# Start of a sandwich layer (attention and factored ffn) on eight cores: the last row of wqkv spread by TensorE, wo and residual loads moved later, the exponent's bound ranked first

## The chip, the cores and the metric

The kernel runs on all 8 cores of one Trainium2 chip. Each core takes 2 of the 16 sequences and shares nothing with the others but the chip's memory. The metric is the device time in microseconds of the slowest core.

## The reference

For x of 16 x 2048 x 1024 the layer computes two steps, each "x plus a layer norm of something computed from a layer norm of x":

```python
x = x + layernorm(attn(layernorm(x), Wq, bq, Wk, bk, Wv, bv, Wo, bo))
x = x + layernorm(ffn(layernorm(x), G1_R, G2_R, G1_I, G2_I, bias_real, bias_imag))
# attn: 16 heads of 64, 4 key/value heads, rotary q and k, causal softmax(q k / 8) v, then Wo
# ffn:  W_real, W_imag (512 x 512) = einsum('abcd,cefg->abefdg', G1, G2);
#       out_real = xr @ W_real.T - xi @ W_imag.T + b_r;  out_imag = xr @ W_imag.T + xi @ W_real.T + b_i
```

## The kernel before, in words

Each core works through 32 tiles of 128 tokens (16 for each of its two sequences); g is the tile. A tile goes through these steps, which are also the names in the order lists:

- `load` x (512 KB), `st1`, `ag1`, `ep1`, `r1`, `n1` and `xb`: layer norm, normalized x in bf16. `xp` and `xc` turn it for the first three tiles through TensorE, `xtd` for the later ones by a transposing DMA.
- `qkv`: three products of 512 columns (thirds nb = 0, 1, 2; the first holds k and v). `rot` (VectorE, two instructions into pa and pb) and `rotp` (GpSimd, two subtractions) make the rotary q and k; `vc` copies v. `kp`, `kc`, `qp`, `qc` turn q and k of the first two tiles, `ktd` and `qtd` the rest.
- The bound: softmax needs no running maximum, since a bound on the scores is subtracted. `sq` (ScalarE) sums squares of q and k, `nt` (TensorE) turns them, `bmax`, `krun`, `bprod` (VectorE), `bsq` (GpSimd) and `cb` (VectorE) make the bias. The exponential of tile g, and its first score `s`, stand behind `cb(g)`.
- `s` (two heads of scores), `exp` (ScalarE), `mask` (GpSimd), `av` (four small products), `rec` and `norm` (VectorE), `ctd` (transposing DMA), `wo` (two products), `we`, `r2`, `x1` (adds the residual `xr`, loaded again from memory).
- The second layer norm (`x1b`, `x1d`), `ffn` (two products with the unfolded weights), `fe`, `x2`, `y`, and the store `yo`.

The layer norm's 1024th column is folded away: column 1023 of xb is set to 1, row 1023 of the weights holds the bias, and the true last row of the weights is subtracted from all other rows. For wqkv this is `sub` (VectorE, L963, three instructions for each third), whose second operand is the last row, present on all partitions in ctxt; for the ffn weights it is `fsub` (L975, four instructions) after the two casts into x1t (L944). The ffn weights are made at the start by 128 small products (L788), copied out by ScalarE and VectorE.

Who works when: `plan()` simulates the five engines with a duration for every step and writes one order list for each engine. VectorE, GpSimd and SP pick, whenever they are free in this simulation, the ready step with the lowest rank (second entry of a row in `side`; so `cb` at 2 is behind `rot` at 1). The compiled program follows these lists in order on each engine, with semaphores for what each step needs; a step whose input is late holds up what is behind it. Times at which the first weights and x tiles land are assumed (`done["wqd", nb]`).

TensorE works in two modes. In mode 64 a dense product is cut in two halves of 64 rows, and two products run side by side on the lower and the upper rows (`d` events, L774, shapes 64x512); scores work in the same mode. In mode 0 it does whole 128-row products (`f` events, L774, shapes 128x512), the `av` products and transposes. The knobs `look`, `early` and `full` steer when it leaves mode 64 and when a new product begins on the upper rows. `warm` events are products whose result nobody reads, in the last tile, where TensorE waits.

The start's loads: SP issues x(0), x(1), tables and small things (hardware queue). GpSimd issues eye, g1, the last row of wqkv sent to all 128 partitions (ctxt, L1286), six pieces of wqkv (L1289, two for a third, cast to bf16 on the way), and in its order list before `rotp(0, 0)` bo (L1298) and the two halves of wo (L1300). `xr(0)` (L1471) and loads 2 to 4 (L1464) wait for the thirds of wqkv.

## Time and profile before

| | |
|---|---|
| time, 3 runs | 833.89 us median, 832.08 to 834.46 |
| the profiled execution | 835.77 us, span of its slowest core 834.2 |
| spans of the cores | 824.5 to 834.2 us, granted clock 0.968 to 0.987 |
| busy: TensorE, VectorE, ScalarE, GpSimd | 758.1, 590.8, 621.6, 507.2 us |
| moved by DMA | 92.64 MB, 111 GB/s on the mean |

The profile is one execution on its slowest core. PE is TensorE, PEld its weight loads, DVE is VectorE, ACT ScalarE, POOL GpSimd, SP the SyncE; a trailing q is the engine's queue of DMA issues and waits. The granted clock is TensorE's, as a share of 2.4 GHz. Rows of merged instructions carry the start of the first and the time from there to the end of the last.

### The profile page before, as it was taken

The page shows a single profiled execution, that of the slowest core. Times are in us where ns is not written, and L with a number is a line of the kernel's source. Part 1 is how long each engine was busy: PE and PEld are TensorE (multiplying, and loading weights), DVE is VectorE, ACT ScalarE, POOL GpSimd, SP SyncE. Part 2 cuts the span into 40 slices and gives each one's busy share as a digit, 9 for nine tenths or more (in the row PEclk, how much of TensorE's full clock was granted, in tenths as well). Part 3 has the DMA queues.
Part 4 walks back from the last instruction along what each step waited for, and adds up shares of the span by engine and source line. Part 5 has one row for each costly group of instructions (what it writes and reads, how often), then busy time and mean ns, then how long its engine had stood idle before and what let it go on. Part 6 is the DMA issues. An engine that isn't in the chain of part 4 may idle for free.

```text
span 834.2 us, 27243 instructions; the slowest of 8 cores (824.5 to 834.2 us)
## 1 busy us (share of the span) xinstructions
PE 758.1 (91%) x9173; PEld 413.5 (50%) x9173; DVE 590.8 (71%) x1352; ACT 621.6 (75%) x683; POOL 507.2 (61%) x752
## 2 busy tenths in 40 slices
PE   2388998999998999999999999989999999998994
PEld 2134454555554555554555655545555555554541
DVE  6687698777667778658677998866776576774643
ACT  2005565998887999989896666879999999998910
POOL 5379597874467665556558689765754545453422
PEclk9788899999999999999999999999999999999987
DMA  8973667755444545336436577553443333242201
GB/s 163 203 160 69 139 128 161 139 137 115 113 91 91 131 105 119 94 83 134 120 105 109 130 164 142 153 104 80 107 105 79 92 82 94 65 115 78 65 27 50
DMA packets 155782, 92.64 MB, mean 111 GB/s; under 512 B 138432, under 2 KB 141664, under 8 KB 155648
## 3 DMA queue, kind: packets, MB, share of 16 engines
q1 hardware_dynamic: 150912, 84.70, 43.5%
q0 software_dynamic: 4736, 6.21, 4.9%
q8 instruction: 77, 1.26, 0.6%
q14 instruction: 57, 0.47, 0.2%
HBM read 46.11 MB, written 16.78 MB: 75 GB/s over the span
## 4 chain that ended last, share of the span: by engine, by line
PE 58%; issue 9%; DVE 9%; DMA 9%; POOL 8%; ACT 4%; SPq 2%; DVEq 0%; POOLq 0%; ACTq 0%
PE dn_ps L774 32%; PE dn_ps L903 12%; PE s_ps L881 12%; DMA xf<-x 5%; ACT e_s L1269 3%; POOL rot L1343 3%; DMA wqkv_s<-wqkv 2%; DVE st L947 2%; DVE x1f L1145 1%; POOL e_s L1351 1%; DVE pb L1054 1%; DMA ctxt<-ctxs 1%; POOL xb L1316 1%; PE dn_ps L864 1%; DVE pa L1052 1%
## 5 line engine op out<-in xcount | busy, mean ns | idle before, releaser
L1269 ACT ACTIVATE e_s<-s_ps,cbias 128x1024 bf16<-128x1024 f32 x544 | 566.3, 1117 | 107.4 <-PE s_ps L881 105.7
L774 PE MATMUL dn_ps<-wqkv_s,xt_s 64*128 64x512 bf16 (+1 forms) x1427 | 305.5, 385 | 16.6 <-DVE wqkv_s L963 13.4
L774 PE MATMUL dn_ps<-wo_s,ctxt 64*128 64x512 bf16 (+1 forms) x910 | 228.6, 382 | 2.0 <-DMA ctxt<-ctxs 0.7
L881 PE MATMUL s_ps<-qt_s,kt_s 64*128 64x512 bf16 x1088 | 211.2, 384 | 7.0 <-ACT e_s L1269 4.9
L774 PE MATMUL dn_ps<-wffn_s,x1t 64*128 64x512 bf16 (+1 forms) x960 | 211.0, 386 | 1.0 <-DVE x1f L1117 0.4
L903 PEld LDWEIGHTS dn_ps<-v_s,e_s 128*128 128x128 bf16 x4180 | 146.8, 98 | 82.9 <-issue 80.7
L903 PE MATMUL dn_ps<-v_s,e_s 128*128 128x65 bf16 x4180 | 171.8, 195 | 14.2 <-DVE pb L1054 3.9
L774 PEld LDWEIGHTS dn_ps<-wqkv_s,xt_s 64*128 64x128 bf16 (+1 forms) x1427 | 109.8, 96 | 87.7 <-issue 29.6
L1343 POOL TENSOR_TENSOR rot<-pa,pb 128x256 bf16<-128x256 f32 (+1 forms) x96 | 73.2, 763 | 74.2 <-DVE pb L1054 73.7
L1351 POOL TENSOR_SCALAR_AFFINE_SELECT e_s<-e_s 128x512 bf16<-128x512 bf16 x128 | 85.0, 688 | 49.3 <-ACT e_s L1269 49.3
L881 PEld LDWEIGHTS s_ps<-qt_s,kt_s 64*128 64x128 bf16 x1088 | 60.6, 93 | 89.9 <-issue 70.2
L774 PEld LDWEIGHTS dn_ps<-wo_s,ctxt 64*128 64x128 bf16 (+1 forms) x910 | 80.6, 95 | 45.0 <-issue 12.0
L774 PEld LDWEIGHTS dn_ps<-wffn_s,x1t 64*128 64x128 bf16 (+1 forms) x960 | 73.1, 96 | 49.9 <-issue 14.8
L947 DVE BATCH_NORM_STATS2 st<-x1f 128x6 f32<-128x512 f32 x128 | 85.5, 682 | 3.1
L1343 POOL TENSOR_TENSOR rot<-pb,pa 128x256 bf16<-128x256 f32 (+1 forms) x96 | 76.9, 801 | 0.0
L1172 DVE COPY fo<-dn_ps 128x512 f32<-128x512 f32 x62 | 42.3, 686 | 48.6 <-PE dn_ps L774 48.5
L1242 ACT ACTIVATE sqs<-rot 128x1024 bf16<-128x1024 bf16 x32 | 33.8, 1057 | 56.5 <-POOL rot L1343 56.5
L1052 DVE TENSOR_TENSOR pa<-dn_ps,cos_s 128x512 f32<-128x512 f32 (+1 forms) x91 | 53.8, 591 | 20.4 <-PE dn_ps L774 20.0
L1117 DVE TENSOR_TENSOR x1f<-dn_ps,bob 128x512 f32<-128x512 f32 x60 | 40.8, 681 | 27.4 <-PE dn_ps L774 26.9
L1145 DVE SCALAR_TENSOR_TENSOR x1f<-x1f,rs,xr 128x1024 f32<-128x1024 f32 x32 | 46.7, 1458 | 17.9 <-POOL rs L1374 17.9
L947 DVE BATCH_NORM_STATS2 st<-xf 128x6 f32<-128x512 f32 x64 | 42.5, 677 | 22.2 <-DMA xf<-x 22.0
L1388 POOL TENSOR_TENSOR rs<-ve,power 128x1 f32<-128x1 f32 x32 | 17.6, 550 | 61.3 <-DVE ve L950 61.0
(97 smaller groups left out, 764.8 us busy)
## 6 DMA issues: line engine op xcount, KB each, us to landing
xf<-x SPq DMA_DIRECT2D x32, 512.0 KB, 5.0
xr<-x SPq DMA_DIRECT2D x32, 512.0 KB, 4.2
y<-x1f SPq DMA_DIRECT2D x31, 512.0 KB, 3.1
...
wo_s<-wo POOLq DMA_DIRECT2D x2, 1024.0 KB, 23.6
...
ctxt<-ctxs SPq DMA_TRANSPOSE x31, 3.4
```

The source lines that it names most:

```text
L774: mm = t.matmul(f32_of(job), src, w[rows, m * width + nb * 512:m * width + (nb + 1) * 512], start=start, stop=stop, tile_position=(at, 0))
L881: mm = t.matmul(ps[:, o + 512 * b:o + 512 * b + 512], ktv[rows, H, kv_slot(g, blk)], qt[g % QT_BUFS][rows, 4 * H * 128:(4 * H + 4) * 128], ...
L903: mm = t.matmul(ps[:, o + h * 65:o + (h + 1) * 65], esb[:, es + h * 128:es + (h + 1) * 128], vsb[:, at:at + 65], start=(idx == 0 and h == ...
L947: v.bn_stats(out=dst[:, 6 * nb:6 * nb + 6], in_=src[:, 512 * nb:512 * nb + 512]).then_inc(out_sem, 1)
L1052: v.tensor_tensor(out=bass.AP(pa[q % 3], 0, [[512, 128], [64, w], [2, 32], [1, 2]]), in0=src, in1=bass.AP(cost, i * 32, [[512, 128], [0, w ...
L1117: v.tensor_tensor(out=x1f[g % X1_BUFS][:, cs], in0=f32_of(("wo", g, nb)), in1=bob[:, cs], op=ALU.add).then_inc(v_we, 1)
L1145: v.scalar_tensor_tensor(out=x1f[g % X1_BUFS][:], in0=x1f[g % X1_BUFS][:], scalar=rs2[g % 2][:, 0:1], in1=xr[g % R_BUFS][:], op0=ALU.mult, ...
L1172: v.tensor_copy(out=fo[:, 512 * nb:512 * nb + 512], in_=f32_of(("ffn", g, nb))).then_inc(v_fe, 1)
L1242: a.activation(out=sqs[:], in_=rot[g % 2][:, 0:1024], func=AF.Square, accum_out=qkp[g % 2][:, 0:1]).then_inc(a_sq, 1)
L1269: a.activation(out=bass.AP(esb, ea, [[E_WIDTH, 128], [eb - ea, 2], [1, 512]]), in_=bass.AP(ps, o, [[2048, 128], [512, 2], [1, 512]]), func ...
L1343: op = p.tensor_tensor(out=out, in0=in0, in1=in1, op=ALU.subtract)
L1351: p.affine_select(out=esb[:, es:es + 512], in_=esb[:, es:es + 512], pattern=[[0, 4], [1, 128]], compare_op=ALU.is_ge, fill=zero, base=0, c ...
```

## The change

Four things are edited, and the order lists change with them.

1. The last row of wqkv is no longer sent to all partitions by DMA. Two small DMAs bring it into one partition of ctxs; TensorE multiplies it by a column of ones (three products of one row and 512 columns, ahead of the ffn weight products), and ScalarE copies the results to ctxt. `sub` waits for these copies in place of the DMA.
2. bo and wo are issued before `rotp(1, 1)` instead of `rotp(0, 0)`; `xr(0)` waits for `cb(0)` instead of the last third of wqkv.
3. `fsub` becomes ready with `cb(0)` instead of `st1(2, 1)`.
4. `bmax`, `krun`, `bprod`, `cb` and `bsq` get rank -1, ahead of all else on their engines.

In the plan, moreover: the assumed landing times and early DMA times are longer, TensorE is taken at half speed up to 48 us, the first three thirds are whole 128-row products, ten warm products follow `qkv(0, 1)`, and the knobs are look 300, early 4, full 0 (500, 1, 1 before).

```diff
-WARM = (4, 3, 34, 3)
+COLD = 48000
+WARM = (4, 3, 34, 3, 10)
...
-    kn = dict(look=500, early=1, full=1, q=0.0, w=4.2, f=6.2)
+    kn = dict(look=300, early=4, full=0, q=0.0, w=4.2, f=6.2)
...
-        "bmax": ("DVE", 2, 340, 423, tiles, lambda g: (("nt" if g < PE_NORM else "nr2", g), old("bprod", g - 1))),
+        "bmax": ("DVE", -1, 340, 423, tiles, lambda g: (("nt" if g < PE_NORM else "nr2", g), old("bprod", g - 1))),
...
-        "fsub": ("DVE", 6, 1160, 1250, [(k,) for k in range(4)], lambda k: (("st1", 2, 1),)),
+        "fsub": ("DVE", 6, 1160, 1250, [(k,) for k in range(4)], lambda k: (("cb", 0),)),
...
-        "bsq": ("POOL", 1, 530, 560, tiles, lambda g: (("bprod", g), old("cb", g - 1))),
+        "bsq": ("POOL", -1, 530, 560, tiles, lambda g: (("bprod", g), old("cb", g - 1))),
...
-        "xr": ("SP", 4, 420, 4000, tiles, lambda g: (("wqd", 2), old("x1", g - R_BUFS))),
+        "xr": ("SP", 4, 420, 4000, tiles, lambda g: (("cb", 0), old("x1", g - R_BUFS))),
...
-        done["wqd", nb] = 21000.0 + 6000.0 * nb
+        done["wqd", nb] = 21000.0 + 8500.0 * nb
-    done["x", 1] = 8000.0
+    done["x", 1] = 9500.0
...
+                if name in ("load", "xr") and t < 62000:
+                    dur = 9500
...
-            tail = a_next == n_avs and not parked and lane[64] is None and (lane[0] is None or not lane[0][64])
+            tail = (a_next == n_avs or pos["qkv"] <= 3) and not parked and lane[64] is None and (lane[0] is None or not lane[0][64])
...
-                end = t + (PE_FULL if act == "f" else PE_MM)
+                end = t + (PE_FULL if act == "f" else PE_MM) * (2 if t < COLD else 1)
...
+                        if w["job"] == ("qkv", 0, 1):
+                            order["PE"].append(("warm", WARM[4]))
...
             t.wait_ge(s_g1, 16 * 2)
+            t.wait_ge(s_wl, 16 * 2)
+            t.wait_ge(v_set, 7)
+            for nb in range(3):
+                t.matmul(dn_ps[:, nb * 512:(nb + 1) * 512], bass.AP(vsb, 64, [[KV_SLOTS * 260, 1], [0, 128]]),
+                         ctxs[nb // 2][0:1, nb % 2 * 512:nb % 2 * 512 + 512], start=True, stop=True).then_inc(p_wl, 1)
...
-                        t.matmul(s_ps[:, 0:512], eyeb[:], wo[:, 0:512], start=True, stop=True)
+                        t.matmul(s_ps[:, 0:512], eyeb[:], bass.AP(eyeb, 0, [[128, 128], [0, 4], [1, 128]]),
+                                 start=True, stop=True)
...
-                    if unmet(s_wl, 16):
-                        v.wait_ge(s_wl, 16)
+                    if unmet(a_wl, 3):
+                        v.wait_ge(a_wl, 3)
...
+            for nb in range(3):
+                a.wait_ge(p_wl, nb + 1)
+                a.activation(out=ctxt[:, nb * 512:(nb + 1) * 512], in_=dn_ps[:, nb * 512:(nb + 1) * 512],
+                             func=AF.Copy).then_inc(a_wl, 1)
...
-            p.dma_start(out=ctxt[:, 0:1536], in_=bass.AP(wlast_t, 0, [[0, 128], [1, 1536]])).then_inc(s_wl, 16)
+            p.dma_start(out=ctxs[0][0:1, 0:1024], in_=bass.AP(wlast_t, 0, [[1536, 1], [1, 1024]])).then_inc(s_wl, 16)
+            p.dma_start(out=ctxs[1][0:1, 0:512], in_=bass.AP(wlast_t, 1024, [[1536, 1], [1, 512]])).then_inc(s_wl, 16)
...
-                if ev == ("rotp", 0, 0):
+                if ev == ("rotp", 1, 1):
                     p.dma_start(out=bob[:], in_=bass.AP(bo_t, 0, [[0, 128], [1, 1024]])).then_inc(s_bo, 16)
...
-                    if unmet(s_wq[2], 16 * 2):
-                        s.wait_ge(s_wq[2], 16 * 2)
+                    if g == 0:
+                        if unmet(v_cb, 1):
+                            s.wait_ge(v_cb, 1)
```

`krun`, `bprod` and `cb` are edited as `bmax` is.

## Rows read from the trace of the kernel before

**Rows 1.** the page's busy time, share and instructions by engine:
```profile
PE 758.1 (91%) x9173; PEld 413.5 (50%) x9173; DVE 590.8 (71%) x1352; ACT 621.6 (75%) x683; POOL 507.2 (61%) x752
```

**Rows 2.** stretches: busy us (instructions) by engine, granted clock, DMA share, GB/s:
```profile
45.00:50.00 5.00, 4.81 (x41) 2.41 (x39) 3.16 (x6) 0.00 (x0) 4.59 (x4) 0.86 1.08 181
...
60.00:70.00 10.00, 8.16 (x60) 3.28 (x60) 8.26 (x26) 3.84 (x9) 8.23 (x13) 0.83 0.54 113
70.00:80.00 10.00, 9.02 (x98) 4.22 (x94) 8.13 (x23) 6.08 (x7) 10.00 (x17) 1.00 0.03 8
80.00:100.00 20.00, 17.01 (x139) 8.97 (x141) 11.64 (x33) 9.89 (x16) 11.04 (x17) 0.74 0.63 136
...
600.00:700.00 100.00, 98.21 (x1331) 55.16 (x1328) 67.02 (x150) 92.80 (x102) 54.22 (x81) 1.00 0.35 86
```

**Rows 3.** timeline, 20 to 48 us: start, duration, instruction, idle time before it:
```profile
24.31 3.57 PE L774 MATMUL dn_ps<-wqkv_s,xt_s 128*128 128x512 bf16 x8 [5.90 <-DVE wqkv_s L963]
...
27.39 0.61 POOL L1298 DMA_DIRECT2D bob<-bo  x1
...
28.01 1.54 POOL L1300 DMA_DIRECT2D wo_s<-wo  x2
29.34 0.69 DVE L947 BATCH_NORM_STATS2 st<-xf 128x6 f32<-128x512 f32 x1 [5.11 <-DMA xf<-x]
...
31.53 2.57 DVE L963 TENSOR_TENSOR wqkv_s<-wqkv_s,ctxt 128x2048 bf16<-128x2048 bf16 x3
...
38.32 0.33 SPq L1471 DMA_DIRECT2D xr<-x  x1
...
39.13 3.70 DVE L963 TENSOR_TENSOR wqkv_s<-wqkv_s,ctxt 128x2048 bf16<-128x2048 bf16 x3
...
43.28 4.13 PE L774 MATMUL dn_ps<-wqkv_s,xt_s 128*128 128x512 bf16 x20 [5.46 <-DVE wqkv_s L963]
```

**Rows 4.** timeline, 50 to 70 us: tile 0's bound and the first score:
```profile
50.33 0.68 DVE L1052 TENSOR_TENSOR pa<-dn_ps,cos_s 128x512 f32<-128x512 f32 x1
...
55.49 0.43 PE L864 MATMUL s_ps<-eyef,qkp 128*128 128x128 f32 x2
...
57.97 0.42 DVE L1063 TENSOR_REDUCE qkm<-s_ps 128x2 f32<-128x256 f32 x1
...
66.36 0.54 POOL L1400 TENSOR_TENSOR bsq<-bprod,power 128x1 f32<-128x1 f32 x1
...
67.53 0.14 DVE L1085 TENSOR_SCALAR cbias<-bsq 128x1 f32<-128x1 f32 x1
...
69.00 0.38 PE L881 MATMUL s_ps<-qt_s,kt_s 64*128 64x512 bf16 x2
```

**Rows 5.** DMA issues and queues, and wo's three figures for the time to landing:
```profile
ctxt<-wlast POOLq DMA_DIRECT2D x1, 384.0 KB, 10.4
...
q0 software_dynamic: 1428, 1.42, 96.8%
...
DMA to landing us min/median/max: 19.8/23.6/27.3
```

**Rows 6.** the stretch 84 to 86 us, and TensorE's timeline behind it:
```profile
84.00:86.00 2.00, 0.74 (x3) 0.23 (x3) 0.89 (x4) 1.91 (x4) 1.20 (x3) 0.50 0.49 93
...
85.87 3.35 PE L774 MATMUL dn_ps<-wo_s,ctxt 64*128 64x512 bf16 x14 [0.36 <-DMA ctxt<-ctxs]
```

**Rows 7.** the ffn subtraction's line by stretch; xb's instructions, ns min/median/max:
```profile
35.00:48.00 13.00, 5.58 (x4) 0.56 1.04 212
...
L1316 POOL TENSOR_SCALAR xb<-xf,rs x5: 1204/1210/3007, 11.9 to 59.5; 128x1023 bf16<-128x1023 f32 x5
```

**Rows 8.** TensorE's groups by shape, 100 to 800 us: busy us, mean ns, idle before:
```profile
L881 PE MATMUL s_ps<-qt_s,kt_s 64*128 64x512 bf16 x1062 | 205.5, 383 | 5.7 <-ACT e_s L1269 3.5 <-DVE x1f L1117 1.4
...
L774 PE MATMUL dn_ps<-wffn_s,x1t 128*128 128x512 bf16 x48 | 14.7, 381 | 0.0
...
L774 PE MATMUL dn_ps<-wo_s,ctxt 128*128 128x512 bf16 x33 | 10.2, 382 | 0.0
```

More of the change, by code:

```diff
@@ L129, in plan @@
                lambda g: (("qkv", g, 0), ("av", AVS_BEFORE[NT] - 1) if g >= KV_SLOTS else None)),
-        "bmax": ("DVE", 2, 340, 423, tiles, lambda g: (("nt" if g < PE_NORM else "nr2", g), old("bprod", g - 1))),
-        "krun": ("DVE", 2, 130, 232, tiles, lambda g: (("bmax", g),)),
-        "bprod": ("DVE", 2, 130, 208, tiles, lambda g: (("krun", g), old("bsq", g - 1))),
-        "cb": ("DVE", 2, 110, 150, tiles,
+        "bmax": ("DVE", -1, 340, 423, tiles, lambda g: (("nt" if g < PE_NORM else "nr2", g), old("bprod", g - 1))),
+        "krun": ("DVE", -1, 130, 232, tiles, lambda g: (("bmax", g),)),
+        "bprod": ("DVE", -1, 130, 208, tiles, lambda g: (("krun", g), old("bsq", g - 1))),
+        "cb": ("DVE", -1, 110, 150, tiles,
                lambda g: (("bsq", g), ("e", first[g - 1] - 1) if g >= 2 else None)),
@@ L667, in build_nc @@
         v_xc, v_kc, v_qc = sem("dve_xt"), sem("dve_kt"), sem("dve_qt")
+        p_wl, a_wl = sem("pe_wlast"), sem("act_wlast")
         p_cp, p_x1p, v_cc, v_x1c = sem("pe_ctx_turned"), sem("pe_x1_turned"), sem("dve_ctxt"), sem("dve_x1t")
@@ L721, in wait_bank @@
                             t.wait_ge(v_fl, 2)
+                    else:
+                        if unmet(a_wl, 3):
+                            t.wait_ge(a_wl, 3)
             def need_input(what, g, nb):
@@ L799, in _ @@
             t.wait_ge(v_set, 7)
+            pe_done = {"s": 0}
             for ev in order["PE"]:
@@ L851, in _ @@
                 elif name == "warm":
-                    if unmet(a_e, len(UNITS)):
-                        t.wait_ge(a_e, len(UNITS))
+                    if unmet(v_fl, 2):
+                        t.wait_ge(v_fl, 2)
+                    if pe_done["s"]:
+                        if unmet(a_e, len(UNITS)):
+                            t.wait_ge(a_e, len(UNITS))
                     for _ in range(ev[1]):
-                        t.matmul(s_ps[:, 0:512], eyeb[:], wo[:, 0:512], start=True, stop=True)
+                        t.matmul(s_ps[:, 0:512], eyeb[:], bass.AP(eyeb, 0, [[128, 128], [0, 4], [1, 128]]),
+                                 start=True, stop=True)
                 elif name == "nt":
@@ L884, in _ @@
                     mm.then_inc(p_s, 1)
+                    pe_done["s"] += 1
                 else:
@@ L958, in _ @@
                         v.wait_ge(s_wq[nb], 16 * 2)
-                    if unmet(s_wl, 16):
-                        v.wait_ge(s_wl, 16)
+                    if unmet(a_wl, 3):
+                        v.wait_ge(a_wl, 3)
                     for c, n, rows in ((0, 4, 128), (4, 3, 128), (7, 1, 127)):
```

## The prediction

> **What bounds the kernel now.** I read the engine totals first, then the stretches, then the first 100 us in order of time. TensorE is busy 758.1 of 834.2 us [rows 1]; no other engine comes near. By stretches, it is at 98.21 of 100 us from 600 to 700 us [rows 2], where the rest is mode switches and short waits, and the weak places are all early: 8.16 of 10 at 60 to 70 us, 17.01 of 20 at 80 to 100 us and there at a granted clock of 0.74 [rows 2]. So from about 100 us on the kernel is TensorE's queue of work, and the start is worth what TensorE loses in it, idle or at half speed. Eight 128-row products took 3.57 us from 24.31 us (0.43 us each, the 1.2 GHz level) [rows 3]; at full speed a pair of half-row products starts every 0.22 us. The granted clock at 45 to 50 us, 0.86, is the rise to 2.4 GHz after a few busy microseconds [rows 2].
>
> The start is a chain with three gates, one for each 512-column third of wqkv: DMA landing, VectorE's subtraction of the last row (sub), then the product. The third gate opens last: its bytes are down when xr is issued, at 38.32 us (that queue waits for them), sub begins at 39.13 and takes 3.70 us, and the product starts at 43.28 us [rows 3]. After it comes a second chain, the exponent's bound: the transpose nt(0) runs at 55.49, but bmax(0) only at 57.97, bsq(0) at 66.36, cb(0) at 67.53 and the first score at 69.00 us [rows 4]. That is 12.0 us (67.53 - 55.49) for five tiny steps; their own times add to about 2.5 us with hand-overs (0.43 for nt, 0.42 for bmax, 0.54 for bsq, 0.14 for cb, and for krun and bprod an estimate of 0.2 each after the cb row: 1.9 us). The wait is VectorE's and GpSimd's queues, where other work is ranked ahead.
>
> **Part by part.** The sum is in microseconds of TensorE's lead at 100 us, which I carry to the end unchanged.
>
> **Spread of the last row.** Gone from GpSimd's queue is a 384 KB broadcast that sits ahead of wqkv [rows 5]. That queue moved 1.42 MB in the 10 us from 20 to 30 us [rows 5], 0.142 MB/us, so 0.384 MB is 2.7 us; two small issues instead of one (0.61 us for such an issue, the bob row [rows 3]) give back 0.5. Wqkv lands 2.2 us earlier. Bounds: 0 (the queue is held by the chip's memory, not by these bytes) and 2.7. Added are three one-row products of 512 columns, 3 x 0.43 = 1.3 us, on a TensorE that is idle then, and three copies on a ScalarE that is idle then. They stand ahead of the ffn weight products, so that chain and xc(0) slip by some 1.5 us (an estimate: the 1.3 and a short wait for the two small loads); the first sub starts no later than the first landing allows by more than 1 us, and that is the first gate, which does not set the third. Nothing from it.
>
> **Third gate.** VectorE sits 5.11 us until 29.34 us on a load of x [rows 3], while the second third had landed; sub(1) starts only at 31.53. The new plan assumes 9.5 us for such loads, so that VectorE's list has sub first. For the third gate I count: landing 2.2 earlier, the 0.8 us from landing to sub (39.13 - 38.32) gone, sub at the 2.57 us of the second third instead of 3.70, 1.1. Together **4.1**, between 1.9 (landing unmoved) and 4.6.
>
> **Full-array products for the first three thirds, ten warm products.** The ten warm ones take 4.3 us at the slow level, in the stretch in which TensorE now waits for the third gate (sub(1) started at 31.53 and took 2.57, so the second product ended near 38, and the third starts at 43.28 [rows 3]), so free if the third gate is later than their end; else up to 0.5 us of the gate. Before, the third product shared TensorE with tile 1's and its result was read at 50.33 us [rows 4], 7 us after its start; alone it takes 1.7 to 3.5 us. This is what makes the bound early. For TensorE itself the gain is the slow running from 43.28 to about 47 us, half of 3.7 us = 1.9 at most and 0 if the clock falls back in the gap. I take **1.0**.
>
> **Bound's steps first.** The third product starts at 39.2 us and is read at 41 to 43. From that read to nt(0) it was 5.2 us (50.33 to 55.49 [rows 4]), and 3 us do for the bound: cb(0) at about 50 and the first score at 51, against 69.00 [rows 4], 18 us earlier. That is no gain by itself, since TensorE had tile 1 to 4 products meanwhile. It pays where that store ran dry: 80 to 92 us. There TensorE is idle and slow at once (0.74 of 2 us busy at 84 to 86, at clock 0.50 [rows 6]); with 3.0 us idle (20 - 17.01 [rows 2]) and 26% of clock over 17 us of work, 4.4 us, the loss is 7.4 us. With products of e and wo ready earlier I take half, **3.5** (bounds 0 and 7.4). From 60 to 70 us 1.84 us are idle and the clock is 0.83 (1.4 us more) [rows 2]: of 3.2 us I take **1.5**.
>
> **GpSimd.** It is busy 8.23 of 10 and then 10.00 of 10 us at 60 to 80 us [rows 2]: between the gates and the dry place it is GpSimd (rotp, xb, masks) that sets the pace of the tiles. It gains the earlier start, but bob and wo are now issued inside its chain, ahead of rotp(1,1), for 0.61 + 1.54 = 2.15 us [rows 3]; before, these stood in an idle stretch. I charge half, **-1.1** (bounds 0 and 2.2).
>
> **ffn subtraction behind cb(0).** Four instructions, 5.58 us of VectorE, between 35 and 48 us; an xb of GpSimd beside them took 3007 ns against a median of 1210 [rows 7]. Moved, 1.8 us of GpSimd come back here, and the same collision waits at 51 to 60 us. I set it to 0; bounds +1.8 and, if all 5.6 us fall on a GpSimd that has no idle time, -5.6. Its result is first wanted by x1d(0), far later. The Trainium skill, page SBUF — State Buffer, "Who interferes with whom", says that a VectorE instruction with two SBUF inputs contends with a GpSimd one that reads SBUF and that the second to issue is blocked. By the row alone the move could be booked as 1.8 us gained; by that rule it shifts the collision and is worth 0; the trace agrees with the rule in its 3007 ns.
>
> **wo later.** Before, wo was issued at 28.01 us and its halves needed 19.8 and 27.3 us [rows 5], behind wqkv and beside the x loads, for one of which VectorE waited the 5.11 us above. Now bob and wo, 2.5 MB, go out behind tile 0's last and tile 1's first rotp, as far behind the third product's read as nt(0), at about 47 us and at 0.142 MB/us need 18 us: down at 65. The first wo product was wanted at 85.87 us [rows 6] and would now be wanted at about 66 to 68. So it is just hidden; x loads 2 to 4 become faster, transposes at 47 to 65 slower. Net 0, bounds +1 and -4. **xr later**: wanted at x1(0), after wo; hidden. It stands in SP's in-order queue, with loads and xtd(3) behind it; it delays them only if cb(0) is later than planned.
>
> Sum: 4.1 + 1.0 + 3.5 + 1.5 - 1.1 = **9.0 us**. The profiled execution has a span of 834.2 us and a time of 835.8, which is 1.9 us over the median 833.89 of the runs shown. So 826.8 for a like execution, and **824.9** as the median.
>
> **Rivals.**
> A. *More than the start.* The bound first on every tile, and a new order, save waits in the middle. The products there waited 5.7 us at the scores in 700 us and less elsewhere [rows 8], so at most 5 more: about 820. For: the waits exist. Against: small and scattered. 0.15.
> B. *Lead given back.* The landing does not move, GpSimd pays 2.2 and wo lands 4 us late: 1.9 + 0.5 + 1.5 + 1 - 2.2 - 2 = 0.7 us: about 833. This is also the case that the spread does not do what it says. 0.12.
> C. *Slower, by one mechanism: half-empty steps.* The plan's knobs are changed too (full off, early 4): full-array products no longer start where only one row group has work, and the other group begins a new job later. Each full-array product that turns into two lone half-row steps costs 0.216 us more. In the middle stand 48 + 33 of them in two rows [rows 8]. From 42 on (9.0 / 0.216) the change loses; all 81 cost 17.5: 842. Against: a lane alone is rare before, and after each group of products the full-array mode is still chosen. With half of the others lost beyond that point (61 x 0.216 = 13.2, less 9.0), 838. 0.12.
> Forecast: 0.61, its own range 821 to 829.
>
> **Numbers.** The 8 in 10 range takes in A and most of B: 817 to 834. 0.3% is 2.5 us, about what a measurement of this kernel can tell from no change. Faster: forecast 0.61, A 0.15, a little of B 0.04 = 0.80; same: the rest of B and C's edge, 0.10; slower: 0.10.
>
> **What the changed profile would show.** First: xf and wqkv landings 2 us earlier, and sub(2) at about 36 to 37. Second: sub of 2.5 us each, third product before 40. Third: bmax directly behind nt, first score at 51 +/- 3. Fourth: in 78 to 92 us TensorE near full and at 1.00. Fifth: wo landing before the first wo product waits on anything. Sixth: 128-row products in the middle still about 90 and the half-row count unchanged. I am wrong if the score is early and the dry place has only moved to 60 to 75 us, or if TensorE's busy sum from 100 us on grows.

## The result, and the profile after: 4.05% slower

The changed kernel takes 867.01 us (median of 4 runs, 866.08 to 868.35) against 833.43 for the kernel before (4 runs on the same chip). The ratio is 1.0405, interval 1.0383 to 1.0427: 33.6 us slower, where 9.0 us faster was forecast. The profiled execution has a span of 864.5 us on its slowest core. Here and below a ratio comes from undisturbed executions alone; a few medians also hold disturbed ones.

The page's busy time after; TensorE is busy 9.5 us longer than before [rows 1] in a span 30.3 us longer:

```profile
PE 767.6 (89%) x9241; PEld 426.3 (49%) x9241; DVE 589.5 (68%) x1352; ACT 622.2 (72%) x686; POOL 510.0 (59%) x753
```

The same stretches as in [rows 2] and [rows 6], and 35 to 40 us (start:end, width, then busy us and instructions of PE, PEld, DVE, ACT, POOL, granted clock, DMA share, GB/s):

```profile
35.00:40.00 5.00, 3.29 (x9) 1.18 (x10) 3.70 (x8) 0.00 (x0) 1.37 (x3) 0.54 0.00 0
...
60.00:70.00 10.00, 5.71 (x48) 2.66 (x44) 7.59 (x13) 3.85 (x6) 9.08 (x12) 0.80 1.11 114
70.00:80.00 10.00, 6.13 (x32) 3.04 (x34) 3.14 (x13) 0.00 (x0) 2.19 (x3) 0.51 1.08 215
80.00:100.00 20.00, 13.31 (x100) 5.99 (x98) 9.80 (x25) 6.00 (x8) 10.45 (x14) 0.74 0.63 69
84.00:86.00 2.00, 0.00 (x0) 0.00 (x0) 0.00 (x0) 0.00 (x0) 0.00 (x0) 0.50 1.38 109
600.00:700.00 100.00, 97.13 (x1287) 55.15 (x1282) 67.21 (x151) 89.99 (x101) 57.38 (x87) 0.98 0.41 97
```

From 60 to 100 us TensorE is busy 25.2 us, where before it was 34.2 (8.16 + 9.02 + 17.01). In 84 to 86 us no engine computes at all while the DMA share is 1.38. At 35 to 40 us it is the other way round: the DMA queues stand still, where they were full before [rows 2, 7]. The loads were moved from an empty stretch into a full one.

The gates, against [rows 3] (timeline: start, duration, instruction, idle time before it and its releaser):

```profile
12.35 1.43 PE L794 MATMUL dn_ps<-ctxs,v_s 1*128 1x512 bf16 x3 [12.35 <-DMA ctxs<-wlast]
...
33.93 3.01 DVE L983 TENSOR_TENSOR wqkv_s<-wqkv_s,ctxt 128x2048 bf16<-128x2048 bf16 x3
...
40.77 0.69 DVE L1072 TENSOR_TENSOR pa<-dn_ps,cos_s 128x512 f32<-128x512 f32 x1 [1.72 <-PE dn_ps L783]
...
41.97 3.71 DVE L983 TENSOR_TENSOR wqkv_s<-wqkv_s,ctxt 128x2048 bf16<-128x2048 bf16 x3
...
46.04 4.15 PE L783 MATMUL dn_ps<-wqkv_s,xt_s 128*128 128x512 bf16 x26 [1.96 <-DVE wqkv_s L983]
```

On these slowest cores the third product starts 2.8 us later than before; by the medians of the eight cores it is 0.9 us later (44.5 against 43.6 us). Its weights were there, with the DMA queues empty from 35 us; VectorE's list has the rotary of the second product ahead of the third subtraction, and that product waits for the second subtraction.

The bound and what follows it, against [rows 4]:

```profile
54.55 0.69 PE L883 MATMUL s_ps<-eyef,qkp 128*128 128x128 f32 x2
...
57.39 0.51 POOL L1368 TENSOR_TENSOR rot<-pa,pb 128x128 bf16<-128x128 f32 x1 [0.74 <-DVE pb L1074]
...
58.32 0.55 POOL L1425 TENSOR_TENSOR bsq<-bprod,power 128x1 f32<-128x1 f32 x1
58.32 1.32 SPq L1504 DMA_TRANSPOSE xt_s<-xb  x1
58.83 0.64 POOL L1323 DMA_DIRECT2D bob<-bo  x1
...
59.19 0.14 DVE L1105 TENSOR_SCALAR cbias<-bsq 128x1 f32<-128x1 f32 x1
...
59.47 1.53 POOL L1325 DMA_DIRECT2D wo_s<-wo  x2
59.48 0.38 PE L900 MATMUL s_ps<-qt_s,kt_s 64*128 64x512 bf16 x2
...
59.74 0.50 SPq L1497 DMA_DIRECT2D xr<-x  x1
...
73.87 1.04 PE L783 MATMUL dn_ps<-wqkv_s,xt_s 64*128 64x512 bf16 x4 [5.22 <-DMA xt_s<-xb]
...
87.77 0.58 PE L783 MATMUL dn_ps<-wqkv_s,xt_s 64*128 64x512 bf16 x1 [6.69 <-DMA xt_s<-xb]
```

From nt to cb it is 4.6 us in place of 12.0, and the first score runs at 59.48 against 69.00. But the transposing DMA of tile 3, bo, both halves of wo and the residual go out within 1.9 us of each other. The DMA view from 55 to 90 us (queues: packets, MB, share of the 16 engines; issues: KB each, median us to landing):

```profile
q1 hardware_dynamic: 5088, 2.23, 53.4%
q0 software_dynamic: 1200, 2.62, 46.1%
...
wo_s<-wo POOLq DMA_DIRECT2D x2, 1024.0 KB, 23.1
...
bob<-bo POOLq DMA_DIRECT2D x1, 512.0 KB, 15.4
xr<-x SPq DMA_DIRECT2D x1, 512.0 KB, 15.6
xt_s<-xb SPq DMA_TRANSPOSE x2, 13.9
```

The two queues split the engines' time about in half, and everything in flight is late: a transpose takes 13.9 us in the median, where it took 3.3 in the kernel before from 54 to 100 us. The Trainium skill, DMA: Bandwidth & Descriptors, "Queues, rings and completion order", says that each DMA engine takes turns, packet by packet, between the queues that have work for it. The 53.4 and 46.1% show that both queues were served in the same stretch; that the turns go packet by packet they do not show, as 5088 packets stand against 1200.

TensorE's shapes from 100 to 800 us, against [rows 8] (busy us, mean ns, idle before):

```profile
L783 PE MATMUL dn_ps<-wo_s,ctxt 128*128 128x512 bf16 x8 | 2.5, 379 | 0.0
L783 PE MATMUL dn_ps<-wffn_s,x1t 128*128 128x512 bf16 x5 | 1.4, 379 | 0.0
```

81 whole-array products of these kinds became 13. And the last tile (timeline):

```profile
826.67 3.61 PE L783 MATMUL dn_ps<-wo_s,ctxt 128*128 128x512 bf16 x16 [1.04 <-DVE ctxt L1012]
...
830.12 7.50 PE L873 MATMUL s_ps<-eyeb 128*128 128x512 bf16 x34
...
837.46 3.62 PE L783 MATMUL dn_ps<-wffn_s,x1t 128*128 128x512 bf16 x16
...
839.53 0.69 DVE L1192 COPY fo<-dn_ps 128x512 f32<-128x512 f32 x1 [6.72 <-PE dn_ps L783]
841.21 1.28 DVE L1165 SCALAR_TENSOR_TENSOR x1f<-x1f,rs,xr 128x1024 f32<-128x1024 f32 x1 [0.19 <-POOL rs L1399]
...
850.14 1.01 PE L864 MATMUL dn_ps<-eyeb,x1b 128*128 128x128 bf16 x8 [9.06 <-POOL x1b L1458]
```

ffn(30) stands behind wo(31) and the 34 warm products. VectorE waits 6.72 us for it, with the residual step of tile 31 behind that copy, and TensorE then waits 9.06 us for x1b, where it waited 3.86 before. In the kernel before, ffn(30) is done ahead of wo(31).

Two tables serve all that follows. The first has, in profiled executions on the slowest core, the start of the 13th, 272nd, 331st and 544th (last) exponential, the time from the last one to the end, and TensorE's idle time over the whole span (the span less the union of its matmuls). The first column shows the start of the kernel, the next ones the middle.

| kernel | 13th | 272nd | 331st | 544th | last to end | idle |
|---|---|---|---|---|---|---|
| before | 99.9 | 441.8 | 544.9 | 796.5 | 37.7 | 76.2 |
| after | 116.7 | 456.1 | 561.8 | 819.4 | 45.1 | 96.8 |
| b_wo_late | 116.6 | 460.0 | 565.2 | 815.6 | 37.7 | 93.7 |
| a_wo_back | 96.0 | 441.6 | 549.2 | 809.7 | 45.7 | 87.8 |
| b_knobs | 99.2 | 434.0 | 554.1 | 807.9 | 44.9 | 91.5 |
| b_knobs_tail | 100.1 | 433.7 | 553.3 | 812.0 | 40.4 | 85.9 |
| b_full0 | 100.2 | 442.5 | 547.2 | 813.5 | 36.0 | 85.8 |
| b_early4 | 100.5 | 437.2 | 553.4 | 809.6 | 33.1 | 87.4 |
| a_knobs | 106.6 | 456.6 | 565.6 | 820.0 | 40.8 | 93.9 |
| a_wo_back_knobs | 95.5 | 444.8 | 557.2 | 810.8 | 40.8 | 83.4 |
| a_wo_back_late | 94.3 | 441.8 | 547.7 | 807.9 | 45.7 | 83.7 |
| a_warm0 | 93.9 | 441.9 | 547.8 | 808.8 | 38.1 | 84.4 |
| b_spread | 98.6 | 440.6 | 545.0 | 797.4 | 36.4 | 82.0 |
| b_spread_late | 98.7 | 441.1 | 544.4 | 795.4 | 37.7 | 78.7 |
| b_ranks | 94.4 | 439.3 | 543.6 | 801.0 | 32.7 | 78.5 |
| best_a | 99.2 | 442.7 | 547.6 | 800.8 | 33.5 | 80.0 |
| c_times | 93.7 | 448.7 | 558.8 | 809.0 | 40.7 | 83.9 |

These are readings of one core each, and the cores differ: in the changed kernel the 13th exponential starts between 105.8 and 116.7 us, so that 116.7 is the extreme and not the rule. The second table has medians over the eight cores of the same executions. Its last three columns say how much work TensorE has begun by 100, 200 and 600 us, in us more or less than in the kernel before. This is an estimate: a product of 128 rows and 512 columns counts 0.216 us, a smaller one by its size, and the warm products and the spread are left out.

| kernel | 13th | 13th to last | last to end | work at 100 | at 200 | at 600 |
|---|---|---|---|---|---|---|
| before | 99.8 | 691.7 | 36.3 | 0 | 0 | 0 |
| after | 107.3 | 706.0 | 45.0 | -4.1 | -10.2 | -20.8 |
| b_wo_late | 114.8 | 692.5 | 36.5 | -10.3 | -12.8 | -13.7 |
| a_wo_back | 96.0 | 708.3 | 45.3 | +6.3 | -0.3 | -13.0 |
| a_wo_back_late | 94.1 | 708.6 | 45.1 | +7.2 | -1.8 | -11.0 |
| b_spread_late | 98.2 | 694.6 | 36.4 | +1.3 | +0.4 | +1.0 |
| b_ranks | 93.5 | 703.9 | 32.7 | +4.4 | +2.4 | -0.1 |
| best_a | 97.3 | 696.2 | 34.9 | +1.2 | -1.9 | -2.0 |
| b_knobs | 99.4 | 705.1 | 45.0 | +1.2 | -4.9 | -10.8 |
| b_full0 | 99.7 | 707.0 | 35.8 | +1.1 | -5.5 | -8.3 |
| b_early4 | 100.3 | 707.7 | 32.9 | -0.8 | -0.2 | -9.7 |
| c_times | 94.1 | 709.2 | 40.4 | +7.1 | -0.3 | -12.9 |

By these medians the changed kernel loses 7.5 us up to the 13th exponential, 14.3 from there to the last and 8.7 behind it.

### The profile page after: what moved, and what is told of

Read it like the earlier page. It is cut to its first block, busy times and chain, and to the rows that moved or that the text cites. A ratio compares the mean times of both kernels' runs of the same rounds, so it can differ in the third digit from the quotient of the medians.

```text
span 864.5 us, 27399 instructions; the slowest of 8 cores (850.1 to 864.5 us)
## 1 busy us (share of the span) xinstructions
PE 767.6 (89%) x9241; PEld 426.3 (49%) x9241; DVE 589.5 (68%) x1352; ACT 622.2 (72%) x686; POOL 510.0 (59%) x753
## 4 chain that ended last, share of the span: by engine, by line
PE 55%; issue 11%; POOL 11%; DMA 10%; DVE 7%; ACT 3%; SPq 1%; DVEq 0%; POOLq 0%; ACTq 0%
PE dn_ps L783 30%; PE dn_ps L923 11%; PE s_ps L900 10%; DMA xt_s<-xb 7%; POOL rot L1368 3%; DMA xf<-x 2%; ACT e_s L1293 2%; POOL e_s L1376 2%; DVE st L967 1%; DVE pb L1074 1%; PE s_ps L873 1%; POOL xb L1341 1%; POOL x1b L1458 1%; DMA ctxs<-wlast 1%; DMA ctxt<-ctxs 1%
## 5 line engine op out<-in xcount | busy, mean ns | idle before, releaser
L783 PE MATMUL dn_ps<-wqkv_s,xt_s 64*128 64x512 bf16 (+1 forms) x1425 | 312.5, 391 | 23.3 <-DMA xt_s<-xb 12.7
L783 PE MATMUL dn_ps<-wo_s,ctxt 64*128 64x512 bf16 (+1 forms) x1000 | 251.9, 378 | 2.2 <-DVE ctxt L1012 1.0
L783 PE MATMUL dn_ps<-wffn_s,x1t 64*128 64x512 bf16 (+1 forms) x937 | 225.4, 380 | 3.4 <-DVE ctxs L1124 1.9
L923 PEld LDWEIGHTS dn_ps<-v_s,e_s 128*128 128x128 bf16 x4220 | 145.9, 98 | 93.9 <-issue 92.8
L1368 POOL TENSOR_TENSOR rot<-pa,pb 128x256 bf16<-128x256 f32 (+1 forms) x96 | 80.6, 839 | 81.2 <-DVE pb L1074 80.4
L783 PEld LDWEIGHTS dn_ps<-wo_s,ctxt 64*128 64x128 bf16 (+1 forms) x1000 | 87.4, 94 | 45.8 <-issue 6.8
L900 PEld LDWEIGHTS s_ps<-qt_s,kt_s 64*128 64x128 bf16 x1088 | 63.4, 93 | 83.9 <-issue 65.9
L783 PEld LDWEIGHTS dn_ps<-wffn_s,x1t 64*128 64x128 bf16 (+1 forms) x937 | 77.3, 95 | 42.2 <-issue 9.2
L1368 POOL TENSOR_TENSOR rot<-pb,pa 128x256 bf16<-128x256 f32 (+1 forms) x96 | 78.7, 820 | 0.0
L1137 DVE TENSOR_TENSOR x1f<-dn_ps,bob 128x512 f32<-128x512 f32 x64 | 43.8, 686 | 51.2 <-PE dn_ps L783 51.0
L1192 DVE COPY fo<-dn_ps 128x512 f32<-128x512 f32 x59 | 40.4, 686 | 37.7 <-PE dn_ps L783 37.2
L967 DVE BATCH_NORM_STATS2 st<-xf 128x6 f32<-128x512 f32 x64 | 42.3, 675 | 18.2 <-DMA xf<-x 18.0
L1074 DVE TENSOR_TENSOR pb<-dn_ps,sin_s 128x512 f32<-128x512 f32 (+1 forms) x91 | 53.6, 589 | 0.0
L1165 DVE SCALAR_TENSOR_TENSOR x1f<-x1f,rs,xr 128x1024 f32<-128x1024 f32 x32 | 43.7, 1364 | 10.3 <-POOL rs L1399 10.1
```

Source lines behind the costliest of these rows:

```text
L783: mm = t.matmul(f32_of(job), src, w[rows, m * width + nb * 512:m * width + (nb + 1) * 512], start=start, stop=stop, tile_position=(at, 0))
L900: mm = t.matmul(ps[:, o + 512 * b:o + 512 * b + 512], ktv[rows, H, kv_slot(g, blk)], qt[g % QT_BUFS][rows, 4 * H * 128:(4 * H + 4) * 128], ...
L923: mm = t.matmul(ps[:, o + h * 65:o + (h + 1) * 65], esb[:, es + h * 128:es + (h + 1) * 128], vsb[:, at:at + 65], start=(idx == 0 and h == ...
L967: v.bn_stats(out=dst[:, 6 * nb:6 * nb + 6], in_=src[:, 512 * nb:512 * nb + 512]).then_inc(out_sem, 1)
L1074: v.tensor_tensor(out=bass.AP(pb[q % 3], 0, [[512, 128], [64, w], [2, 32], [1, 2]]), in0=src, in1=bass.AP(sint, i * 32, [[512, 128], [0, w ...
L1137: v.tensor_tensor(out=x1f[g % X1_BUFS][:, cs], in0=f32_of(("wo", g, nb)), in1=bob[:, cs], op=ALU.add).then_inc(v_we, 1)
```

## The experiments

Names beginning with a are the changed kernel with something put back; the others are the kernel before with something of the change in it.

### Where wo is issued

**a_wo_back** puts bo and wo back in front of the first rotp; **b_wo_late** is the opposite, on the kernel before with its order lists untouched.

```diff
-                if ev == ("rotp", 1, 1):
+                if ev == ("rotp", 0, 0):
```

> The changed kernel with bo and wo issued ahead of rotp(0,0) again; every order list stays as it is. Theory 1 (collision): wo's 2.5 MB then fall into the stretch from 35 to 58 us in which the DMA engines stand nearly idle, the transposes of x for tiles 3 and 4 land in 3 to 5 us instead of 12 to 15, and the 17 us of lag that the slowest core has at the 13th exponential shrink to under 5: about 852, 13 to 17 us under the changed kernel. Theory 2 (the late start of the gates through the last row's small loads makes the lag): no more than 3 us gained, 864. Theory 3 (the order lists of the steady part cost it all): 867, no change.

Measured: 1.0309 (1.019 to 1.0429), the profiled span 855.4 us, 9.1 shorter. The runs scatter so much that this interval overlaps the changed kernel's; the traces tell more. On the slowest cores the 13th exponential comes 20.7 us earlier than in the changed kernel, by the medians of the eight cores 11.3 earlier, and 3.8 earlier than before, so at the start this edit accounts for the whole loss. The 11.3 us reach the end almost whole: the last exponential is 10.3 us earlier (804.3 against 814.6, medians), in the same order lists. The rest of the loss is behind the start.

> The kernel before with bo and wo issued ahead of rotp(1,1) instead of rotp(0,0), every order list as it is. Theory 1 (wo's transfer makes the transposes beside it land late): transposes of x and q for tiles 2 to 4 land in 8 to 15 us instead of 3 to 4, and the kernel loses 8 to 18 us: 842 to 852. Rival (in the changed kernel only the new order made the transposes urgent): under 3 us lost, 834 to 837.

Measured: 849.46 us, 1.0152 (1.0121 to 1.0184), and 16.7 us of delay at the 13th exponential on the slowest core, 15.0 by the medians, twice the changed kernel's 7.5. Its timeline and its DMA view from 50 to 78 us:

```profile
76.42 1.14 PE L774 MATMUL dn_ps<-wqkv_s,xt_s 64*128 64x512 bf16 x4 [15.76 <-DMA xt_s<-xb]
```

```profile
q0 software_dynamic: 1200, 2.62, 57.7%
q1 hardware_dynamic: 1440, 1.64, 26.9%
...
xt_s<-xb SPq DMA_TRANSPOSE x2, 10.9
```

One wait of TensorE for one transpose, 15.76 us, is the whole cost, and every core has such a wait, of 13.9 to 15.8 us, where before none waited over 0.4 us for one; that transfer took 18.6 us from issue to landing, beside 3.2 for the next. No order list differs here from the kernel before, so the place of these DMAs alone costs about 13 us. In the changed kernel the same waits come to 6.4 to 11.9 us, by core.

### The knobs

**b_knobs** is the kernel before with the knobs 300, 4, 0; **a_knobs** the changed kernel with 500, 1, 1; **a_wo_back_knobs** has wo back too; **b_full0** and **b_early4** change one knob each.

```diff
-    kn = dict(look=500, early=1, full=1, q=0.0, w=4.2, f=6.2)
+    kn = dict(look=300, early=4, full=0, q=0.0, w=4.2, f=6.2)
```

> The kernel before with only the knobs changed to look 300, early 4, full 0. If the knobs are the second cause: 843 to 850, slower by 10 to 16. If they matter only together with the other edits: within 4 us of the kernel before. The list of TensorE has 72 lone half-row steps and 83 full-array products against 20 and 149, so the half-empty steps alone would cost 52 x 0.216 - 26 x 0.216 = about 6 us: 839.

Measured: 854.37 us, 1.0265 (1.0226 to 1.0304). TensorE's groups of it from 100 to 800 us, and its waits there (us, times, longest):

```profile
L774 PE MATMUL dn_ps<-wffn_s,x1t 128*128 128x512 bf16 x4 | 1.2, 378 | 0.0
L774 PE MATMUL dn_ps<-wo_s,ctxt 128*128 128x512 bf16 x1 | 0.4, 378 | 0.0
```

```profile
PE dn_ps L903 <- POOL e_s L1351: 6.5, 9, 1.9
PE dn_ps L864 <- ACT sqs L1246: 5.9, 8, 2.2
PE dn_ps L774 <- DVE ctxs L1104: 4.3, 9, 1.0
```

81 whole-array products became 5, as rival C had it, but the 18.6 us of added span hold more than lone steps. In TensorE's order list lone half-row steps went from 20 to 72, and a lone step keeps the array for about 0.216 us where its half of a pair costs 0.108: 52 x 0.108 = 5.6 us. TensorE's idle time grew by 15.3 us: waits in the middle (before, the same three came to 1.4, 2.1 and 1.1 us), and 7.8 us of it beyond 800 us. So idle time is the larger part.

> The changed kernel with only the knobs back at 500, 1, 1. If the knobs cause the late lag: 851 to 856. If the loss is in the start or in the rest of the plan: 863 to 871.

Measured: 860.89 us, 1.0345 (1.0282 to 1.0409), some 5 us better than the changed kernel by the ratios, whose intervals overlap.

> As a_wo_back, and the three knobs of the plan back at look 500, early 1, full 1. Theory 1 with knobs as the second cause (some 16 us of lag arise between the 331st exponential and the end): 837 to 842. Theory 1 without the knobs (another part of the new plan makes that lag): within 4 us of a_wo_back, about 852.

Measured: 852.24 us, 1.0208 (1.0145 to 1.027). With both large suspects put back 17 us are still missing, although the start is ahead of the kernel before (13th exponential at 95.5 us). That called for c_times, below.

> The kernel before with the knob full at 0 alone (look 500, early 1). TensorE's list then has 88 lone half-row steps and 81 full-array products against 20 and 149, and the last ffn(30) product stands ahead of the last wo product as before. Theory (lone steps cost their 0.108 us each and no more, and the tail is untouched): 68 x 0.108 = 7 us slower, 841. Rival (the order of the middle costs more than the steps, as in the run with all knobs): 845 to 855.

Measured: 849.52 us, 1.0174 (1.0148 to 1.02). The list has 88 lone steps in place of 20, 68 x 0.108 = 7.3 us; the rest is idle time (85.8 against 76.2).

> The kernel before with the knob early at 4 alone (look 500, full 1). 24 lone steps, 156 full-array products: no cost from steps, tail as before. Theory (the cost of the knobs is full at 0 and, through both together, the tail): within 3 us of before. Rival (late starts of upper-row products leave TensorE waiting in the middle): 840 to 848.

Measured: 847.58 us, 1.0147 (1.0125 to 1.017). Here lone steps hardly rise (24) and whole-array products do not fall, and it is slower all the same: between the 272nd and the 331st exponential, where tile 16 begins the second sequence, it takes 116.2 us where the kernel before takes 103.1. Either knob alone costs 12 to 15 us, together about 22.

### The spread, and the ranks

**b_spread** is the kernel before with the spread by TensorE only; **b_spread_late** puts the three products behind the ffn weight products and the copies behind the ffn copies; **a_wo_back_late** does so in a_wo_back; **b_ranks** gives the bound's steps rank -1 only. The lines below are those of a_wo_back_late.

```diff
-            t.wait_ge(s_wl, 16 * 2)
-            t.wait_ge(v_set, 7)
-            for nb in range(3):
-                t.matmul(dn_ps[:, nb * 512:(nb + 1) * 512], bass.AP(vsb, 64, [[KV_SLOTS * 260, 1], [0, 128]]),
...
             for part in range(2):
                 t.wait_ge(v_gl, part + 1)
...
+            t.wait_ge(s_wl, 16 * 2)
+            t.wait_ge(v_set, 7)
+            for nb in range(3):
+                t.matmul(dn_ps[:, nb * 512:(nb + 1) * 512], bass.AP(vsb, 64, [[KV_SLOTS * 260, 1], [0, 128]]),
...
             for part in range(2):
                 t.wait_ge(e_wg[part], 8)
```

> The kernel before with only the last row's spread moved to TensorE and ScalarE, every order list as it is. As forecast, wqkv lands about 2 us earlier. Theory 3 (the small loads land at 12 us behind six wqkv pieces and hold the ffn weight products, so the first gate opens 3 us later): first product at 27 instead of 24.3, third product near 43 either way since VectorE's list waits on x(2): within 2 us of before. If the forecast's step was right: 2 us faster.

Measured: 835.37 us against 836.48, ratio 0.9979 (0.9965 to 0.9992). Wqkv landed earlier (a median of 19.1 us from issue to landing, 21.6 before), yet the third subtraction began at 39.77 against 39.13 before.

> The changed kernel with wo issued at its old place and the three spreading products put behind the ffn weight products, the three copies likewise; every order list as it is. Theory 3 (the small loads hold up the first gate by 3 us and through it the third): first product at 24 to 25 instead of 27.5, third at 43 instead of 46, and 2 to 3 us faster than the changed kernel with wo back (860 measured with much scatter, 857 its profiled run): 854 to 858. Rival (the gates have slack behind them): no change against it.

Measured: 855.17 us, 1.0205 (1.0169 to 1.0242); the interval overlaps that of a_wo_back. The gates moved: by the medians of the eight cores the first subtraction began at 21.2 us against 23.0 in a_wo_back, and the third product at 42.3 against 44.4.

> The kernel before with the spread by TensorE alone, its three products behind the ffn weight products and its copies behind the ffn copies, so that the weight products do not wait for the small loads (landed at 12.35 us); all lists as before. The spread ahead of them measured 0.998. Theory (the early gate costs about 1 to 2 us of what the spread gives): 0.995 to 0.998. Rival (the first gate does not set the third): 0.998 again.

Measured: 834.61 us (12 runs) against 837.22 (17 runs), 0.9979 (0.9955 to 1.0003). VectorE's timeline of it:

```profile
29.63 2.77 DVE L972 TENSOR_TENSOR wqkv_s<-wqkv_s,ctxt 128x2048 bf16<-128x2048 bf16 x3
...
36.23 0.69 DVE L1061 TENSOR_TENSOR pa<-dn_ps,cos_s 128x512 f32<-128x512 f32 x1 [0.86 <-PE dn_ps L778]
...
37.44 3.70 DVE L972 TENSOR_TENSOR wqkv_s<-wqkv_s,ctxt 128x2048 bf16<-128x2048 bf16 x3
```

All gates are chained through VectorE: third subtraction behind the rotary of product two, behind product two, behind the second subtraction. The late place starts the third 1.7 us ahead of the kernel before and 2.3 ahead of b_spread, and its first subtraction is ahead of b_spread's by as much (medians 21.3 against 23.5). At the end nothing of it can be measured: it and b_spread have the same ratio.

> The kernel before with bmax, krun, bprod, cb and bsq at rank -1 (fsub stays ready with st1(2,1)), plan otherwise as before. As forecast the first score comes 8 to 10 us earlier, at about 60. If that is worth what the forecast said: 3 to 5 us faster, 830. Theory 2 of the plan (any of these edits makes a new order for all 32 tiles, with more lone half-row steps and more waits in the middle, and the old one was the better): 838 to 846.

Measured: 835.99 us, 0.9984 (0.9958 to 1.001). The 13th exponential is 5.5 us earlier than before, the last 4.5 us later, and the end is level. From nt(0) to cb(0) it still takes 8.1 us by the medians, against 11.9 before, and the first score comes at 65.7 us and not at 60: the new rank moves bsq(0) from the 25th to the 22nd place of GpSimd's list only.

### The last tile

**a_warm0** is a_wo_back_late without the 34 warm products; **b_knobs_tail** is b_knobs with a plan that may begin wo(31) only once ffn(30) is done, which changes nothing but these products' order.

```diff
-            return (("ctd", g), old("yo", g - X1_BUFS), old("we", g - 1, nb))
+            return (("ctd", g), old("yo", g - X1_BUFS), old("we", g - 1, nb)) + ((("ffn", LAST - 1, 1),) if g == LAST else ())
```

> The kernel of a_wo_back_late without the 34 warm products behind the last wo product; lists otherwise as they are. In the changed kernel ffn(30) stands behind these 34 (7.5 us), and VectorE's list has the copy of ffn(30) ahead of the last residual step, so TensorE waits 9.1 us for x1b(31) instead of 3.9. Theory (the warm products hold up that chain): 6 to 8 us faster than a_wo_back_late, 847 to 849. Rival (the VectorE work of ffn(30) itself, 5 us, is the hold-up, or the slow clock afterwards takes the gain): 852 to 855.

Measured: ratio 1.0134 (1.0096 to 1.0171) against 1.0205: about 6 us less, with intervals that just touch, and 38.1 us from the last exponential to the end in place of 45.7.

> The kernel before with the changed knobs (300, 4, 0), as in the run before that measured 1.0265, but wo(31) may begin only once ffn(30) is done in the plan. The lists are the same up to the last tile; there ffn(30) now stands ahead of wo(31) and the 34 warm products, in place of behind them. Theory (the tail is a cause of its own): the last residual step of VectorE no longer waits for the copy of ffn(30), behind 7.5 us of warm products; the time from the last exponential to the end falls from 45 to 38 to 41 us and the ratio to 1.018 to 1.022. Rival (the 6 us of ffn(30) only move ahead of wo(31), and the chain behind it starts that much later): ratio 1.025 to 1.028.

Measured: 856.55 us, 1.0228 (1.0178 to 1.0278) against 1.0265; these intervals overlap. In the trace the last stretch is 40.4 us in place of 44.9. TensorE's longest wait from 800 us on, here and then in b_knobs:

```profile
PE dn_ps L849 <- POOL x1b L1433: 6.1, 1, 6.1
```

```profile
PE dn_ps L849 <- POOL x1b L1433: 9.0, 1, 9.0
```

So the last tile is a real cost. The times alone do not settle it, but the last stretch does, in which the cores hardly differ: 40.2 to 41.5 us over the eight cores with the order put right, 44.8 to 45.8 without, and 38.0 to 38.8 without the warm products against 44.8 to 45.7. That is about 4 us for the order, and 7 for the warm products, which overlap. It needs both knobs: with either alone ffn(30) stays ahead of wo(31), and the last stretch is no longer than before (36.0 and 33.1 us).

### The plan's assumptions

**best_a** takes into the kernel before the spread at its late place, the ranks, fsub behind cb(0), and the first three thirds as whole products; wo, xr, the knobs and all assumed times stay. **c_times** adds only this to it:

```diff
+COLD = 48000
-        done["wqd", nb] = 21000.0 + 6000.0 * nb
+        done["wqd", nb] = 21000.0 + 8500.0 * nb
-    done["x", 1] = 8000.0
+    done["x", 1] = 9500.0
+                if name in ("load", "xr") and t < 62000:
+                    dur = 9500
-                end = t + (PE_FULL if act == "f" else PE_MM)
+                end = t + (PE_FULL if act == "f" else PE_MM) * (2 if t < COLD else 1)
```

> The kernel before with these parts of the change: spread by TensorE, but its products and copies behind the ffn weight products; bmax to bsq at rank -1; fsub behind cb(0); the first three thirds as full-array products. Knobs, landing times and the place of wo's issue as before. Theory (start gains its few us, wo stays out of the transposes' way, the knobs' cost is not paid): 826 to 831. Rival (a new order for the middle costs what the start gives): 833 to 840.

Measured: 834.66 us (12 runs), 1.0006 (0.9989 to 1.0024), level, as its rival had it. The first score comes 7.5 us earlier than before (61.1 against 68.6, medians), and nothing of that is left at the end.

> The version that measured 1.0006 (kernel before, spread by TensorE behind the ffn weight products, bound's steps first, fsub behind cb(0), first three thirds as whole 128-row products) plus only the changed assumptions of the plan: landings of wqkv 8500 ns apart, x(1) at 9.5 us, loads and xr 9500 ns up to 62 us, TensorE at half speed up to 48 us. wo, xr and the knobs stay as before. TensorE's list then has the same counts as that of the changed kernel with wo and knobs back, which measured 1.0208. Theory (the plan's assumptions make the order that costs): 1.014 to 1.021. Rival (the rest costs: the ten warm products, xr behind cb(0), the spread ahead of the ffn weight products): 0.999 to 1.005, with the 17 us in those three.

Measured: 850.11 us, 1.0153 (1.0105 to 1.0201). Its stretches, and then those of best_a:

```profile
0.00:100.00 100.00, 67.47 (x642) 34.50 (x643) 77.61 (x168) 32.77 (x51) 71.95 (x99) 0.93 0.81 152
100.00:800.00 700.00, 661.64 (x8300) 361.51 (x8295) 489.11 (x1145) 579.44 (x625) 428.00 (x636) 0.98 0.49 107
800.00:900.00 100.00, 36.69 (x282) 17.00 (x280) 20.08 (x39) 11.25 (x12) 12.25 (x19) 0.91 0.07 23
```

```profile
0.00:100.00 100.00, 62.38 (x571) 31.35 (x578) 71.38 (x153) 28.75 (x45) 67.85 (x94) 0.92 0.80 147
100.00:800.00 700.00, 669.11 (x8398) 361.82 (x8434) 498.25 (x1169) 591.41 (x639) 433.23 (x647) 0.98 0.48 109
800.00:900.00 100.00, 22.82 (x190) 11.09 (x190) 15.50 (x30) 2.65 (x4) 7.75 (x12) 0.97 0.03 11
```

In the first 100 us TensorE is 5.1 us busier with the new assumptions; from 100 to 800 us it is 7.5 us less busy, and 13.9 us more work is left behind 800. The assumptions do what they are for at the start and make a worse order for the rest, although nothing in them speaks of times after 62 us. The largest waits in c_times from 100 to 800 us are small and of many kinds; the two largest are:

```profile
PE s_ps L893 <- ACT e_s L1285: 6.8, 13, 2.1
PE dn_ps L876 <- DVE fo L1184: 4.5, 2, 4.2
```

TensorE's list has the same counts of pairs, lone steps, whole products and mode switches as a_wo_back_knobs (1657, 50, 110, 472), which measured 1.0208. The ten warm products, xr behind cb(0) and the early spread are the rest between the two, 0.0055, within their intervals.

No version measured beats the kernel before by more than 0.3%. The nearest is b_spread, 0.2%, whose interval excludes no change.

## Why the prediction was wrong, by its own steps

**What bounds the kernel.** "From about 100 us on the kernel is TensorE's queue of work, and the start is worth what TensorE loses in it" was half of it. A delay or a gain at the start did reach the end where the order lists are the same: b_wo_late is 15.0 us late at the 13th exponential and 15.6 at the last, and a_wo_back is 11.3 us ahead of the changed kernel at the 13th and 10.3 at the last (medians). With other lists it did not: a_wo_back, a_wo_back_late and c_times have 6.3, 7.2 and 7.1 us more work done by 100 us than the kernel before, by 200 us none, and by 600 us 11 to 13 us less. What I carried "to the end unchanged" is carried only if the order list behind it is unchanged, and every edit of the plan rewrote it. This term, the middle and the end of the kernel, stood in the sum at nothing; it measured 23 us by the medians, 14.3 up to the last exponential and 8.7 behind it.

**Spread: right in kind, at the wrong place.** The weights landed earlier, and by more than the 2.2 us: the last piece was down at 33.4 us on the slowest core, against 38.2. But the first gate does set the third, by way of VectorE's list; the step "that is the first gate, which does not set the third" is wrong. In the changed kernel the small loads landed at 12.35 us, the ffn weight products waited behind them, and the first subtraction slipped (23.5 us against 21.9, medians). Behind the weight products the same spread brings the third product 2.1 us forward (b_spread_late, 41.5 against 43.6), ahead of them nothing (b_spread, 43.7).

**Third gate: forecast 4.1 us earlier, came later**, by 2.8 us on the slowest cores (46.04 against 43.28) and 0.9 by the medians. The subtraction did not take 2.57 but 3.71 us, and it stood behind the rotary of product two.

**Bound first: the chain shortened, but not by the rank alone.** It fell from 12.0 to 4.6 us. The rank alone took it only from 11.9 to 8.1 (b_ranks), with the new assumed times it was 4.0 (c_times, medians): where the steps stand in the lists decides, and the assumed times move that too. The first score came at 59.5 and not at 51, since nt(0) ran at 54.55, the gates being late; in time the rank alone is worth nothing measurable.

**wo later: the step that failed first.** "Net 0, bounds +1 and -4" rested on two things. The issue was placed at about 47 us; it stands behind tile 1's first rotary step, which began at 57.39, and bsq(0), so it went out at 58.83 and 59.47. And "transposes at 47 to 65 slower" was written down without a price. The price is 15.76 us in one wait, measured alone at 13 us of the total. The row that could have priced it was in use: a queue that takes 0.142 MB/us needs 18 us for 2.5 MB [rows 5], and a transpose issued in those 18 us can be as late as that. Only wo's own deadline was checked, not what shares the DMA engines with it.

**ffn subtraction: 0, not tested by itself.** It is in best_a, which is level. The collision did move with it: beside the instruction at 61.84 us, which took VectorE 2.45 us (1.76 before), a rotary subtraction of GpSimd took 2.40 us, where the one ahead of it took 0.88.

**Dry place at 80 to 92 us: 3.5 us expected, lost instead.** With wo back TensorE had 6.3 us more work done by 100 us than before, and with the spread late 7.2. So the start's gain exists, 70 to 80% of the 9.0; the changed kernel never has it, being 4.1 us behind there.

**Rival C had the right sign and the wrong size and place.** It said half-empty steps, at most 17.5 us, at 0.12. The knobs cost 22 us alone, of which lone steps are about a quarter; the others are waits in the middle and the last tile, where ffn(30) behind wo(31) and the warm products costs 4 to 7 us. The reason against it, that "after each group of products the full-array mode is still chosen", did not hold: 81 became 13. But most of them became halves of pairs, which keep the array no longer: the changed kernel's list has 50 lone steps against 20, 30 x 0.108 = 3.2 us (an estimate).

**The signs named beforehand.** Weights landed earlier: yes. sub(2) at 36 to 37: no, 41.97. Third product before 40: no. First score at 51: no. TensorE near full at 78 to 92: no, 84 to 86 is empty, and 60 to 80 us went dry as well, 11.84 us busy in place of 17.18. wo landed before its first product waited: yes. 128-row products unchanged: no. TensorE's busy sum beyond 100 us grew: yes, from 693.8 (670.92 + 22.86) to 711.7 us (666.48 + 45.25), partly since work of the start was done there (the first 100 us are 8.4 us less busy).

**What adds up, and what stays open.** Alone, on the kernel before: wo's place 1.5%, the knobs 2.65%, the assumed times 1.5% (c_times over best_a), the rest level. That is 5.6%, the change has 4.05%: these causes overlap, since the knobs and the times act on the same list, as a_knobs shows, which gains some 0.6% from knobs that cost 2.65% elsewhere. Which decision in a list makes it slow isn't settled. Five new lists with changed knobs or times (b_knobs, b_knobs_tail, b_full0, b_early4, c_times) cost 1.5 to 2.7%; two with changed ranks or first thirds were level. In all five the idle time is 7.7 to 15.3 us above the kernel before, spread over waits of 1 to 4 us. From the 13th exponential to the last they take 704 to 709 us, the lists of the kernel before 692 to 695 (b_ranks takes 704 too, but gets it back at both ends).
